# Thirty-two experts of a mixture layer: two sets of four streamed weight buffers, four experts as column tiles

### Which function is being tuned?

```python
B, S, D, E, H, K = (64, 512, 256, 32, 1024, 8)   # B is 16 here: it comes from x
...
merged = jnp.einsum('bked,bke->bed', tok, vals)
ones = jnp.ones(merged.shape[:-1] + (1,), merged.dtype)
h = jnp.einsum('bei,eih->beh', jnp.concatenate([merged, ones], -1), w1)   # w1: (32, 257, 1024)
h = jax.nn.gelu(h, approximate=False)
o = jnp.einsum('bej,ejo->beo', jnp.concatenate([h, ones], -1), w2)        # w2: (32, 1025, 256)
```

### What was edited?

The hardware loop becomes one unrolled pass over eight groups of four experts. There are two sets of four weight buffers, and the transfers of a group wait only for the group two before it. The activations are copied once, ahead of the first matmul, into a zeroed tile in which each expert has 32 columns (16 of them zero). The four experts of a group write to partitions 0, 32, 64 and 96 of the same PSUM banks, and their matmuls alternate. Bias, Gelu, the copy of the transposed hidden layer and the output bias are then done once for a group, on 128 partitions; the bias rows are broadcast to 32 partitions for each expert where they were broadcast to 16. The eight transposes are done once for four experts. The output is stored by one transfer for each expert.

```diff
--- before.py
+++ after.py
@@ -767,109 +767,129 @@
 
 
 H0 = 1024
-EG = 8
+EG = 4
+COL = P // EG
 HK = H0 // P
 
 
-def phase_b(nc, c, d, mergedT, count=E0 // EG):
+def phase_b(nc, c, d, mergedT, count=E0):
 
     with ExitStack() as ctx:
         ph = Phase(nc, ctx, "b")
         ps = ph.psum()
         ident = c["ident"]
...
+
+        w1 = ph.sb("w1", [P, 2, EG, KD, H0])
+        w2 = ph.sb("w2", [P, 2, EG, HK, DM])
+        w1b = ph.sb("w1b", [P, 2, H0])
+        w2b = ph.sb("w2b", [P, 2, DM])
+        mt = ph.sb("mt", [P, KD, E0, COL])
+        hb = ph.sb("hb", [P, H0])
+        h = ph.sb("h", [P, H0])
+        hT = ph.sb("hT", [P, HK, P])
+        o = ph.sb("o", [P, 2, DM])
+        groups = count // EG
+        w1_in = [[ph.counter(f"w1_in{n}_{i}") for i in range(EG)] for n in range(2)]
+        w2_in = [[ph.counter(f"w2_in{n}_{i}") for i in range(EG)] for n in range(2)]
+        b1_in = [ph.counter(f"b1_in{n}") for n in range(2)]
+        b2_in = [ph.counter(f"b2_in{n}") for n in range(2)]
+        merged_set, hidden_made, biased, hidden_done, turned_made, turned, out_made, out_done = (ph.counter(n) for n in (
+            "merged_set", "hidden_made", "biased", "hidden_done", "turned_made", "turned", "out_made", "out_done"))
+        stored = [ph.counter(f"stored{n}") for n in range(2)]
+        with nc.Block() as block:
+            @block.sync
+            def _(sp):
+                def store(g):
+                    sp.wait_ge(out_done.sem, g + 1)
+                    for i in range(EG):
+                        stored[g % 2](sp.dma_start(d["o0"][:, g * EG + i, :], o[COL * i:COL * i + B, g % 2, :]), 16)
+
+                for g in range(groups):
+                    n = g % 2
+                    if g >= 2:
+                        sp.wait_ge(hidden_made.sem, g - 1)
+                    for i in range(EG):
+                        e = g * EG + i
+                        w1_in[n][i](sp.dma_start(w1[:, n, i, :, :], d["w1_0"][e, 0:DM].rearrange("(k p) h -> p k h", p=P)), 16)
+                    if g >= 2:
+                        sp.wait_ge(biased.sem, g - 1)
+                    for i in range(EG):
+                        b1_in[n](sp.dma_start(w1b[COL * i:COL * (i + 1), n, :], d["w1_0"][g * EG + i, DM].partition_broadcast(COL)), 16)
+                    if g >= 2:
+                        store(g - 2)
+                    for i in range(EG):
+                        e = g * EG + i
+                        w2_in[n][i](sp.dma_start(w2[:, n, i, :, :], d["w2_0"][e, 0:H0].rearrange("(k p) h -> p k h", p=P)), 16)
+                    for i in range(EG):
+                        b2_in[n](sp.dma_start(w2b[COL * i:COL * (i + 1), n, :], d["w2_0"][g * EG + i, H0].partition_broadcast(COL)), 16)
+                for g in range(max(0, groups - 2), groups):
+                    store(g)
+                for s in stored:
+                    sp.wait_ge(s.sem, s.n)
+
+            @block.tensor
+            def _(pe):
+                pe.wait_ge(merged_set.sem, 2)
+                for g in range(groups):
+                    n, use = g % 2, g // 2 + 1
+                    if g:
+                        pe.wait_ge(biased.sem, g)
+                    for i in range(EG):
+                        pe.wait_ge(w1_in[n][i].sem, 16 * use)
+                    for half in range(2):
+                        for k in range(KD):
+                            for i in range(EG):
+                                last = nc.tensor.matmul(ps[COL * i:COL * (i + 1), half, :], mt[:, k, g * EG + i, :],
+                                                        w1[:, n, i, k, half * 512:half * 512 + 512],
+                                                        start=k == 0, stop=k == KD - 1, skip_group_check=True)
+                    hidden_made(last)
+                    pe.wait_ge(hidden_done.sem, g + 1)
+                    if g:
+                        pe.wait_ge(turned.sem, g)
+                    for k in range(HK):
+                        last = nc.tensor.transpose(ps[:, 2 + k // 4, k % 4 * P:(k % 4 + 1) * P], h[:, k * P:(k + 1) * P], ident[:, :])
+                    turned_made(last)
+                    pe.wait_ge(turned.sem, g + 1)
+                    if g >= 2:
+                        pe.wait_ge(out_done.sem, g - 1)
+                    for i in range(EG):
+                        pe.wait_ge(w2_in[n][i].sem, 16 * use)
+                    for k in range(HK):
+                        for i in range(EG):
+                            last = nc.tensor.matmul(ps[COL * i:COL * (i + 1), 4 + n, 0:DM], hT[:, k, COL * i:COL * (i + 1)],
+                                                    w2[:, n, i, k, :], start=k == 0, stop=k == HK - 1, skip_group_check=True)
+                    out_made(last)
+
+            @block.scalar
+            def _(act):
+                for g in range(groups):
+                    act.wait_ge(biased.sem, g + 1)
+                    if g:
+                        act.wait_ge(turned_made.sem, g)
+                    hidden_done(nc.scalar.activation(h[:, :], hb[:, :], ACT.Gelu))
+
+            @block.vector
+            def _(dve):
+                link(dve, merged_set, nc.vector.memset(mt[:, :, :, :], 0.0))
+                merged_set(nc.vector.tensor_copy(mt[:, :, :, 0:B], mergedT[:, :, :, :]))
+                for g in range(groups):
+                    n, use = g % 2, g // 2 + 1
+                    dve.wait_ge(b1_in[n].sem, 16 * EG * use)
+                    dve.wait_ge(hidden_made.sem, g + 1)
+                    if g:
+                        dve.wait_ge(hidden_done.sem, g)
+                    biased(nc.vector.tensor_tensor(hb[:, :].rearrange("p (a n) -> p a n", a=2), ps[:, 0:2, :],
+                                                   w1b[:, n, :].rearrange("p (a n) -> p a n", a=2), ALU.add))
+                    dve.wait_ge(turned_made.sem, g + 1)
+                    if g:
+                        dve.wait_ge(out_made.sem, g)
+                    turned(nc.vector.tensor_copy(hT[:, :, :], ps[:, 2:4, :].rearrange("p a (k e) -> p (a k) e", e=P)))
+                    dve.wait_ge(b2_in[n].sem, 16 * EG * use)
+                    dve.wait_ge(out_made.sem, g + 1)
+                    if g >= 2:
+                        dve.wait_ge(stored[n].sem, 16 * EG * (g // 2))
+                    out_done(nc.vector.tensor_tensor(o[:, n, :], ps[:, 4 + n, 0:DM], w2b[:, n, :], ALU.add))
+        ph.clear()
 
 
 HEADS, HD = 16, 8
```

More of the change, by code:

```diff
@@ L779, in phase_b @@
         ident = c["ident"]
[L780 to L872, removed]
```

### What does the profiler show before the change?

The page is one execution under the profiler, slowest core; times in us unless marked ns, Lnnn a source line. Parts: engine busy times, 40 slices in busy tenths (PEclk is TensorE's granted clock), DMA queues, the critical chain, the costliest instruction groups (busy, mean ns, idle before and its releaser), DMA issues. The chain is left out here.

```text
span 6995.8 us, 71504 instructions
## 1 busy us (share of the span) xinstructions
PE 5760.9 (82%) x24900; PEld 2947.8 (42%) x24900; DVE 3808.3 (54%) x8244; ACT 2692.6 (38%) x3560; POOL 1034.3 (15%) x720
## 2 busy tenths in 40 slices
PE   5886887767788888888869896799789867798998
PEld 3544544224322222222224343465455544455567
DVE  5775776114588888888843232555355557322221
ACT  3443443114376766667653232323223324010100
POOL 2332332004301111011111111000000000212112
PEclk8887888988799999999989998899899989899999
DMA  0000001655633233232311211000000013223245
GB/s 23 13 20 14 13 20 38 216 187 191 165 39 47 35 44 42 34 50 36 39 47 48 73 48 65 6 13 19 13 10 15 13 53 108 81 75 91 78 115 137
DMA packets 369011, 415.28 MB, mean 59 GB/s; under 512 B 25696, under 2 KB 342880, under 8 KB 368480
## 3 DMA queue, kind: packets, MB, share of 16 engines
q1 hardware_dynamic: 360608, 392.58, 22.7%
q0 software_dynamic: 6144, 16.79, 0.8%
q10 hardware_dynamic: 1920, 1.57, 0.1%
HBM read 289.75 MB, written 119.54 MB: 59 GB/s over the span
## 5 line engine op out<-in xcount | busy, mean ns | idle before, releaser
L1331 DVE TENSOR_REDUCE c1b_mx<-c1b_psum 128x1 f32<-128x512 f32 x2048 | 1281.5, 682 | 177.3 <-PE c1b_psum L1204 165.2
L1297 ACT ACTIVATE c1b_pT<-c1b_psum 128x1024 f32<-128x1024 f32 x1024 | 1038.0, 1029 | 508.5 <-PE c1b_psum L1240 479.5
L1204 PE MATMUL c1b_psum<-c1b_ks,c1b_qs 48*128 48x512 bf16 x2048 | 598.5, 405 | 168.5 <-DVE c1b_mx L1331 146.7
L1254 PE MATMUL c1b_psum<-c1b_pT,c1b_v 128*32 128x512 f32 x4096 | 590.0, 646 | 0.0
L1240 PE MATMUL c1b_psum<-c1b_qs,c1b_ks 51*128 51x512 bf16 x2048 | 506.0, 397 | 57.6 <-DMA c1b_qs<-c1b_mT 54.0
L1204 PEld LDWEIGHTS c1b_psum<-c1b_ks,c1b_qs 48*128 48x128 bf16 x2048 | 140.4, 94 | 934.8 <-DVE c1b_mx L1331 745.7
L2486 PE MATMUL d_psum<-d_xT,d_w 128*128 128x512 f32 x1024 | 446.2, 596 | 1.8 <-DVE d_xT L2505 1.8
L622 POOL TENSOR_TENSOR a_gm<-a_gm,a_t 128x512 f32<-128x512 f32 x240 | 323.7, 1349 | 155.2 <-DVE a_t L610 128.5
L610 DVE SCALAR_TENSOR_TENSOR a_t<-a_ex,a_bdt,a_psum 128x128 f32<-128x128 f32 x1024 | 278.7, 342 | 91.0 <-PE a_psum L588 41.8
L2513 ACT ACTIVATE d_gate<-d_psum 128x512 f32<-128x512 f32 x128 | 76.4, 597 | 629.1 <-PE d_psum L2486 629.1
L2486 PEld LDWEIGHTS d_psum<-d_xT,d_w 128*128 128x128 f32 x1024 | 196.0, 192 | 242.8 <-issue 242.1
(11 more groups left out here) (396 smaller groups left out, 9691.5 us busy)
## 6 DMA issues: line engine op xcount, KB each, us to landing
b_w<-in_w SPq DMA_DIRECT2D x64, 1024.0 KB, 10.1
scratch_qk_parts<-c1a_parts SPq DMA_DIRECT2D x64, 384.0 KB, 2.6
c_x<-scratch_x SPq DMA_DIRECT2D x48, 512.0 KB, 3.9
d_w<-in_w SPq DMA_DIRECT2D x48, 512.0 KB, 6.0
c1b_qs<-scratch_qk_parts SPq DMA_DIRECT2D x180, 128.0 KB
c1b_ks<-scratch_qk_parts SPq DMA_DIRECT2D x180, 128.0 KB
c_w<-in_w SPq DMA_DIRECT2D x16, 1024.0 KB, 8.1
scratch_x<-c_x SPq DMA_DIRECT2D x32, 512.0 KB, 2.9
```

The lines of the kernel that those rows point to most:

```text
L1204: last = nc.tensor.matmul(ps[:, bank, :], qs[rows, slot, head, m * P:(m + 1) * P], ks[rows, slot, head, :], start=True, stop=True)
L1254: last = nc.tensor.matmul(ps[32 * i:32 * i + 32, 7, :], v1[:, n % 2, m, head, :], pT[:, (4 * w + i) % RING, :], start=m == 0, stop=m == Q - 1,
L1297: prob_made(nc.scalar.activation(pT[:, t % RING:t % RING + 2, :], ps[:, bank:bank + 2, :], ACT.Exp, scale=HD ** -0.5))
L1331: tile_done(nc.vector.tensor_reduce(mx[:, g % 2, m, head % GH, half:half + 1], ps[:, bank, :], AX.X, ALU.max, negate=True))
```

### What were the times without the change?

| what | value |
|---|---|
| median of 3 executions | 6988.23 us (6979.53 to 6992.18) |
| the profiled execution: its own time | 6997.35 us |
| the profiled execution: span | 6995.8 us |
| instructions in the span | 71504 |
| TensorE matmuls busy in the whole span | 5760.9 us (82%) |
| moved by DMA over the whole span | 415.28 MB, mean 59 GB/s |
| first weight transfer of `phase_b` issued | at 1210.04 us |
| first transfer of the phase behind it issued | at 1543.54 us |
| `b_psum<-b_w,b_mt`, hidden layer, 128x512, x256 | 123.0 us busy |
| `b_psum<-b_w,b_hT`, output layer, 128x256, x512 | 116.1 us busy |
| `b_psum<-c_ident,b_h`, transposes, x256 | 21.2 us busy |
| `b_w<-in_w`, x64, 1024 KB each | median 10.1 us from issue to landing |

### What did the forecast say?

Transfers were to bound `phase_b` after: 214 us plus 2 for the start, 4 for the last layer and 6 for stores and end made 226 us, 108 less than 334, so 6988 becomes 6880 us, range 6855 to 6915.

### Did it help?

Run time went down by 1.6%.

| | median us | lowest to highest | executions |
|---|---|---|---|
| before | 6987.32 | 6979.53 to 6992.18 | 4 |
| after | 6880.50 | 6864.20 to 6882.97 | 4 |

The ratio is 0.9843, with a 95% interval of 0.9825 to 0.9861: 106.8 us less. The profiled execution of after took 6882.97 us, its span is 6881.4 us.

The account below looks back on a forecast made before the run.

Parts of the forecast that it names:

- The kernel would take 6880 us: Whole kernel: 108 us less in `phase_b` takes 6988 to 6880 us; faster by over 0.2% had chance 0.94.
- TensorE bound the phase, at 8.62 us an expert: `phase_b` before: TensorE's chain of 8.62 us per expert and four pass boundaries bound its 334 us, not memory.
- Column tiles overlap with float32 weights: Matmuls of `phase_b`: eight 512-column matmuls take 1.06 us on four tiles, 3.60 us on one.
- A group's chain would take 13 us: Each four-expert group: two layers about 2 x 3.6 us, with bias, Gelu, transposes and copy perhaps 13 us.
- The transfers would take 214 us: 70.5 MB and 2.6 MB of bias at 342 GB/s: `phase_b` after: memory sets the end, 73.1 MB at 342 GB/s taking 214 us.
- 4 us for the last layer and 6 us for stores and end: End of `phase_b`: behind the last landing, some 4 us for output layer and bias, 6 us for stores and end.
- The 5.3 us that the prediction read from the store on: End of `phase_b` before: 5.3 us from the store on, read as support for the 6 us after.
- The way to slower, tiles that don't overlap, at the lower clock: `phase_b`: eight groups take about 490 us, kernel ends at 7145 us; slower by over 0.2% had chance 0.03.
- The 53 us that the prediction had for a group's matmuls: Each group in `phase_b`, without tile overlap and at the lower clock: 53 us of matmuls, plus 6 us of series.
- The more likely misses, a rate nearer 310 GB/s and another clock in the phases behind: `phase_b` transfers sustaining nearer 310 GB/s, costing 20 us, or a different granted clock in later phases, no size given.

### Why was the prediction right?

The main cause: before, `phase_b` was bound by TensorE's chain for each expert (8.62 us) and by the gaps between its four passes, and after, by its transfers. The phase fell from 333.5 us to 229.2 us, and the DMA share rose from 0.67 to 0.98. With three quarters of the first-layer weights left out, 25.2 MB, the phase of the changed kernel fell further, to 163.7 us, so it was the transfers that held it at 229.2. Two runs split it. One unrolled pass without tiles took 290.4 us for the phase (6948.8 us in all): 43.1 us from the boundaries. Tiles in the four old passes took 260.4 us (6911.4 us in all): 73.1 us from the tiles. Both together bring 104.3, 11.9 less than the sum, because the transfers are reached as a new floor. A third run shows what in the tiles does it: with all the changed code but a wait between the four experts, so that tiles can't overlap, the phase took 304.5 us. The overlap is worth 75.3 us.

- **The kernel would take 6880 us.** It took 6880.5 us. That the two agree to the half microsecond is luck: the phase saved 104.3 us and not 108, and what stands behind it took anywhere from 5436 to 5465 us in the profiled executions, with the same code.
- **TensorE bound the phase, at 8.62 us an expert.** Right. Unrolled and without tiles the kernel still took 8.62 us for an expert, with the DMA share at 0.76.
- **Column tiles overlap with float32 weights.** Right. With most of the first-layer loads left out, where the hidden layer began without idle time and at a granted clock of 1.00, four experts took 3.62 us, as one took 3.60. The Trainium skill's page "TensorE: Matmul & The Clock Gate", section "Measured speedup vs the span model", has 2.38 times for three column tiles; here four tiles reach 4 times over a run of 32 matmuls.
- **A group's chain would take 13 us.** Too low. After, the hidden layer took 5.1 to 5.9 us and the output layer 5.0 to 6.6, not 3.6, and with bias, Gelu, transposes and copies a group's chain is 15.8 us (10.2 up to the end of the copy, 5.1 of output layer, 0.5 to the end of its bias). The term missed the clock: TensorE now stands idle for 3 to 8 us ahead of a layer, and the layers looked at begin at a granted clock of 0.50 (1.2 GHz) and end at 1.00 (2.4 GHz). It cost next to nothing, since 15.8 is still well under the 27.1 us of transfers; only the last output layer, 5.84 us long, lies on the path.
- **The transfers would take 214 us: 70.5 MB and 2.6 MB of bias at 342 GB/s.** The sum was nearly right, its parts less so. From 2 us behind the first issue to the start of the last output layer it was 215.6 us. But with the bias rows narrowed again the phase fell by 13.9 us, so the 2.6 MB cost nearly twice the 7.7 us that 342 GB/s gives them, and the remaining 70.5 MB came in at about 350 GB/s (in 215.6 - 13.9 = 201.7 us) and not at 342. The two errors mostly offset each other. A single rate hid what the transfers do: 415 GB/s while first-layer weights came in, 348 for those of the second layer, and 219 in a stretch between them.
- **4 us for the last layer and 6 us for stores and end.** Together it was 11.6 us, from the start of the last output layer (1422.70) to the first transfer of the next phase (1434.33). The last layer took 5.84 us instead of 3.6, the first 4.4 of them at the lower clock, and the stores and the end less than 6: from the last bias add's end to the next phase 5.2 us. (The 5.3 us that the prediction read from the store on, before, are 4.9: 1538.68 to 1543.54.)
- **The way to slower, tiles that don't overlap, at the lower clock.** It did not come about. With the overlap taken away by a wait between experts the kernel took 6962.1 us against 6991.7 of before, so even then it was not slower, as the prediction said for the full clock; the granted clock of that phase was 0.91. The 53 us that the prediction had for a group's matmuls in that case are a little low: by its own rows, 8 layers of 3.6 us at half the clock are 57.6.
- **The more likely misses, a rate nearer 310 GB/s and another clock in the phases behind.** Neither came: the steady part ran at 339 GB/s, and the rest of the program ran at a granted clock of 0.92 in both kernels, though inside the phase it fell from 0.92 to 0.71.

Granted clock in the kernel after, by stretch (length; busy time and count of TensorE's matmuls, its weight loads, VectorE, ScalarE, GpSimd; clock; DMA share; GB/s): the first 3 us and a late stretch of a hidden layer, then the first 4.4 us and a late stretch of the last output layer.

```profile
1300.70:1303.70 3.00, 3.00 (x16) 0.85 (x20) 0.00 (x0) 0.00 (x0) 0.00 (x0) 0.50 1.09 325
1304.60:1305.90 1.30, 1.30 (x16) 0.27 (x8) 0.00 (x0) 0.00 (x0) 0.00 (x0) 1.00 1.10 348
1422.70:1427.10 4.40, 4.39 (x44) 2.38 (x48) 0.00 (x0) 0.00 (x0) 0.00 (x0) 0.50 0.00 0
1427.20:1428.40 1.20, 1.20 (x24) 0.54 (x16) 0.00 (x0) 0.00 (x0) 0.00 (x0) 1.00 0.00 0
```

The last two rows have a DMA share of 0.00: nothing is left to hide this layer behind.

The timeline of the end of the phase:

```profile
1422.70 5.84 PE L859 MATMUL b_psum<-b_w,b_hT 128*32 128x256 f32 x64 [3.40 <-DMA b_w<-in_w]
...
1428.67 0.42 DVE L891 TENSOR_TENSOR b_o<-b_psum,b_w2b 128x256 f32<-128x256 f32 x1 [8.10 <-PE b_psum L859]
1429.12 1.70 SPq L805 DMA_DIRECT2D scratch_o<-b_o  x4
1434.33 0.40 SPq L141 DMA_DIRECT2D c1a_w_qkv<-in_w_qkv  x1
```

### What carries over to other kernels?

When one engine's chain and the gaps of a loop both stand above the time of the transfers, price both alone and then take the transfer time as the floor of the sum: 43 and 73 us became 104, not 116. One expert's 16 activation columns held stationary left most of TensorE unused; four such operands, padded to 32 columns and set side by side as column tiles, gave the full factor of four in float32. Order their matmuls alternately (in turn, the phase took 7.7 us more), and don't count on the work done once for four tiles, which alone brought nothing. Once a phase is bound by its transfers, every copy counts: a bias row broadcast to twice the partitions cost 13.9 us of 229.

### What did the runs show of the hardware?

- Four column tiles with float32 operands, their matmuls alternating, did 32 matmuls of 512 columns in 3.62 us, at a granted clock of 1.00; on one tile 8 of them take 3.60.
- Column tiles overlap even when each tile's matmuls stand together in the program: with the four experts in turn the hidden layer took 8.83 us, where four single ones take 14.4, as the next tile starts about four matmuls ahead of the end of the last. With one wait between tiles the layer took 14.7 us (1287.64 to 1302.31).
- First-layer weights came in at 403 to 416 GB/s and second-layer weights at 346 to 351, over stretches of 2 us, with a DMA share above 1 both times. By the code they are 1 MB each, in rows of 4 KB and of 1 KB; whether the length of the rows makes the difference was not tried.
- A broadcast of one row to 32 partitions moved at a worse rate than weight rows: doubling the copies from 16 to 32, 2.6 MB in all, cost 13.9 us (189 GB/s) in a phase whose other transfers ran at a mean of 351 GB/s. Why is open.
- TensorE's granted clock was at 0.50 again at the start of layers of the phase after, behind idle times of 3 to 8 us, while in the unrolled kernel without tiles, where TensorE was idle for about 1 us at a time, it was 0.98 over the phase.
